# Layer 0 attention on head pairs in 64-row halves, with scores accumulated by key differences

### What does this kernel compute?

```python
# layer 0 attention; z is (2, 1024, 128), 16 heads of 64
q = z @ wq @ fcq_w + fcq_b
k = z @ wk @ fck_w + fck_b
v = z @ wv @ fcv_w + fcv_b
scores = jnp.einsum('bihd,bjhd->bhij', q, k) / sqrt(64)
attn = softmax(scores, axis=-1)
out = jnp.einsum('bhij,bjhd->bihd', attn, v)
return out.reshape(b, n, 1024) @ fco_w + fco_b
# then: x + attention; x + routed experts; layer 1 attention; layer 1 experts
```

### What does the change do?

- The unit is now two heads on one block of 512 queries: 16 groups `g` of 8 key tiles instead of 8 steps of 16 units. The two heads sit on rows 0 to 63 and 64 to 127, and each score product is one of 64 rows per head.
- A unit's scores take three terms (leading key x leading query, rest x leading, leading x rest), for two heads six products of 64 rows. For key tiles 0 and 1 two more, from `k_row` and `q_row`, add the maximum and the shift. For kt of 2 and up the products are with the difference of key tile kt and key tile kt-2, and are accumulated onto what the bank pair (`lane[kt % 2]`) holds; the maximum and the shift stay in it.
- Queries are made with two products for each pair of heads, not four.
- PSUM: two lanes of two banks for scores, one pair `look` for the looks, one bank `work` for all small units, one bank `pv`, in place of the ring of three pairs.
- Eight buffers for exponentials (one for each key tile) in place of four of twice the size. The first of the sums of each group goes to VectorE, the other six stay on GpSimd.
- The order is made by `group_of`: look, two scores, look, two value products; small units are put in at fixed places.
- Prologue: the products for the shift, the value weights and the output bias move into the opening of the attention, which makes the eight looks of group 0 and four of group 1.

```diff
-        pair = [... nc.psum_tensor(f"pair{i}", [P, 2, BLK], F32) for i in range(RING)]
+        work = ctx.enter_context(nc.psum_tensor("work", [P, BLK], F32))
+        look = ctx.enter_context(nc.psum_tensor("look", [P, 2, BLK], F32))
+        lane = [ctx.enter_context(nc.psum_tensor(f"lane{a}", [P, 2, BLK], F32)) for a in R2]
...
+def opening():
+
+    looks = [("s", 0, x) for x in range(LOOKS0)] + [("s", 1, x) for x in range(LOOKS_AHEAD)]
+    return ([("q", 0, 0), ("H", 0, 0), looks[0], ("q", 1, 0), looks[1], ("G", 0, 0)] + looks[2:4] + [("B", 0, 0)]
+            + looks[4:8] + [("M", 0, 0), looks[8], ("m", 0, 0)] + looks[9:])
+
+def group_of(g, i):
+
+    n, j = divmod(g, 2)
+    looks = [divmod(LOOKS0 * (g + 1) + LOOKS_AHEAD + 2 * i + a, LOOKS0) for a in range(2)]
+    looks = [("s",) + look for look in looks if look[0] < STEPS]
+    out = looks[0:1] + [("S", g, 2 * i), ("S", g, 2 * i + 1)]
+    if i == 1 and g < STEPS - 1:
+        out.append(("a", g, 1))
+    out += looks[1:2]
+    if i == 1 and g + 1 < STEPS:
+        out.append(("M", g + 1, 0))
+    if i == 0 and g + 2 < STEPS:
+        out.append(("q", g + 2, 0))
+    if i == 1 and j == 0 and n:
+        out.append(("l", n - 1, 0))
+    if i == 2 and g + 1 < STEPS:
+        out.append(("m", g + 1, 0))
+    if i == 2 and j == 0 and n:
+        out.append(("r", n - 1, 0))
+    if i == 0 and j == 1 and n:
+        out.append(("n", n - 1, 0))
+    if i == 1 and j == 1 and n:
+        out.append(("g", n - 1, 0))
...
+    for u in range(2 * i - VALUES_BEHIND, 2 * i + 2 - VALUES_BEHIND):
+        if NT * g + u >= 0:
+            out.append(("V",) + divmod(NT * g + u, NT))
+    return out
...
-                        for h in R2:
-                            buf = buffer("ST", at)[:, h, :]
-                            nc.tensor.matmul(buf, m.ak[:, keys], qq[n % 2][h][:, ts(j, BLK)], start=True, stop=False)
-                            ins = nc.tensor.matmul(buf, m.kb[:, keys], q2[n % 2][:, j, h, :],
-                                                   start=False, stop=True)
+                if at >= 2:
+
+                    pe.wait_ge(exp_done, at - 1)
+                keys = ts(kt, P)
+                buf = lane[kt % 2]
+                terms = [(step_lead, q_lead[g % 3]), (step_rest, q_lead[g % 3]), (step_lead, q_rest[g % 3])]
+                for i, (k, q) in enumerate(terms):
+                    for h in R2:
+                        rows = slice(D0 * h, D0 * (h + 1))
+                        ins = nc.tensor.matmul(buf[:, h, :], k[rows, keys], q[rows, :], start=(kt < 2 and i == 0),
+                                               stop=(kt >= 2 and i == 2), skip_group_check=True)
+                if kt < 2:
...
+                    for h in R2:
+                        rows = slice(D0 * h, D0 * (h + 1))
+                        ins = nc.tensor.matmul(buf[:, h, :], k_row[rows, :], q_row[g % 2][rows, :], start=False, stop=True,
+                                               skip_group_check=True)
...
+            def look_at(g, x):
+                if g or x:
+
+                    pe.wait_ge(look_read, LOOKS0 * g + x)
+                if x == 0:
+
+                    pe.wait_ge(q_led, g + 1)
+                for h in R2:
+                    rows = slice(D0 * h, D0 * (h + 1))
+                    ins = nc.tensor.matmul(look[:, h, :], q_lead[g % 3][rows, ts(x // 2, P)], m.k_lead[rows, ts(x % 2, BLK)],
+                                           start=True, stop=True)
+                ins.then_inc(look_filled, 1)
...
+            def largest(g, x):
+
+                v.wait_ge(look_filled, LOOKS0 * g + x + 1)
+                nc.vector.reduce_max(mx[g % 2][:, x % 2, :, x // 2], look[:, :, :], AX.X).then_inc(look_read, 1)
...
+            def first_sum(g):
+                n, j = divmod(g, 2)
+
+                v.wait_ge(exp_done, unit_of(g, 1) + 1)
...
+                nc.vector.tensor_tensor(psum_k[n % 2][:, j, :, :], prob[0][:, :, :], prob[1][:, :, :], ALU.add
+                                        ).then_inc(first_summed, 1)
```

More of the change, by code:

```diff
@@ L221, in _ @@
                 normalise_block(nc, m, j, xn_ready)
+            v.wait_ge(w_in, 16 * 3)
+            nc.vector.tensor_tensor(bqk[:, :], bq[:, :], bk[:, :], ALU.mult).then_inc(prod_ready, 1)
+            rest(0)
             split(0)
-            rest(0)
-            v.wait_ge(w_in, 16 * 7)
-            nc.vector.tensor_tensor(bqk[:, :], bq[:, :], bk[:, :], ALU.mult).then_inc(prod_ready, 1)
+            rest(1)
             split(1)
-            rest(1)
             split(2)
             v.wait_ge(tail_filled, 1)
[L232 to L239, removed]
+            for h in range(2):
+                half = slice(D0 * h, D0 * (h + 1))
+                nc.vector.tensor_copy(m.q_bias[half, :], wc[half, 2, h:H0:2])
+            nc.vector.tensor_copy(m.shift_c[:, :], wc[0:H0, 2, 32:33])
         @block.gpsimd
@@ L309, in small_products, with products @@
                     nc.tensor.matmul(wc[:, 2, 2 * p:2 * p + 2], fk[:, p, :], bq[:, 2 * p:2 * p + 2], start=True, stop=True)
[L310 to L326, removed]
+                nc.tensor.matmul(wc[0:H0, 2, 32:33], bqk[:, :], one[:, :], start=True, stop=True).then_inc(tail_filled, 1)
+            def products(a):
+                if a == 0:
+                    pe.wait_ge(prod_in, 32)
                 for p in groups[a]:
@@ L338, in _ @@
                 pe.wait_ge(xt_ready, j + 1)
-                def latents(n):
+                for n in range(2):
                     if j:
@@ L353, in _ @@
                 ins.then_inc(vlat_filled, 1)
-                latents(1)
+                products(j)
+            products(2)
             small_products()
[L356 to L364, removed]
 PIECE = 1024
@@ L374, in piece_of @@
     return n if 0 <= n < len(PIECES) else None
[L377 to L397, removed]
+STEPS = 2 * STEPS0
+LOOKS0 = 8
 AT_TURN, AT_LOGITS = QUADS0 + 1, QUADS0 + 2
@@ L400 @@
 STATISTICS_BEHIND = 8
[L401 to L417, removed]
-    return out
-def in_psum(units):
-    return [u for u in units if u[0] not in "rn"]
-FIRST_UNITS = step_units(True, False)
-def step_order(n):
-    return [u[1:] for u in step_script(n) if u[0] == "UNIT"]
-def first_of(n):
-    return len(in_psum(FIRST_UNITS)) + sum(len(in_psum(step_order(s))) for s in range(n))
-def place(n, unit):
-    if n < 0:
-        return in_psum(FIRST_UNITS).index(unit)
-    return first_of(n) + in_psum(step_order(n)).index(unit)
-RING = 3
-def ring_of_pairs():
-    tiles = [("UNIT", u) for u in range(len(in_psum(FIRST_UNITS)))]
-    for n in range(STEPS0):
-        for what, *rest in step_script(n):
-            if what == "ST":
-                tiles.append(("ST", 2 * NT * n + 2 * rest[0] + rest[1]))
-            elif what == "UNIT" and rest[0] not in "rn":
-                tiles.append(("UNIT", place(n, tuple(rest))))
-    return tiles + [("UNIT", first_of(STEPS0))]
-LAST_UNITS = [("l", 0)]
 LAST = STEPS0 - 1
@@ L461, with attention_order @@
 HALF = TPB
-def half_of(k):
-    return k // QUADS0
-def first_head(k):
-    return 4 * (k % QUADS0)
+VALUES_BEHIND = 2
+LOOKS_AHEAD = 4
+def opening():
[24 more added lines that the diff above has]
+        out.append(("g", n - 1, 0))
+    if i == 3 and (n, j) == (AT_TURN, 0):
+        out.append(("R", 0, 0))
+    if i == 3 and n == AT_LOGITS:
+        out.append((("X", "P")[j], 0, 0))
+    for u in range(2 * i - VALUES_BEHIND, 2 * i + 2 - VALUES_BEHIND):
+        if NT * g + u >= 0:
+            out.append(("V",) + divmod(NT * g + u, NT))
+    return out
+def attention_order():
+    out = opening()
+    for g in range(STEPS):
+        for i in range(NT // 2):
+            out += group_of(g, i)
+    return out + [("V", STEPS - 1, NT - 2), ("V", STEPS - 1, NT - 1), ("l", LAST, 0)]
 def l0_attention(nc, m, d):
@@ L495, in l0_attention @@
-        pair = [ctx.enter_context(nc.psum_tensor(f"pair{i}", [P, 2, BLK], F32)) for i in range(RING)]
-        tiles = ring_of_pairs()
-        turn = {tile: i for i, tile in enumerate(tiles)}
-        def buffer(kind, at):
-            return pair[turn[(kind, at)] % RING]
-        def await_buffer(pe, kind, at):
-            i = turn[(kind, at)]
-            if i >= RING:
-                before, count = tiles[i - RING]
-                pe.wait_ge(exp_done if before == "ST" else read, count + 1)
@@ L625, in _ @@
[L625 to L641 removed]
+            pool.wait_ge(step_led, 1)
@@ new lines, in _ @@
+            per = NT - 2
+            for g in range(STEPS - 1):
+                n, j = divmod(g, 2)
+                total = psum_k[n % 2][:, j, :, :]
+                for kt in range(2, NT):
+                    pool.wait_ge(exp_done, unit_of(g, kt) + 1)
+                    if kt == 2:
+                        pool.wait_ge(first_summed, g + 1)
+                    else:
+                        pool.wait_ge(summed, per * g + kt - 2)
```

(173 more changed lines are left out.)

584 lines of the change are left out of this document (235 added, 349 removed).

### What did one profiled run look like?

The page is one execution under the profiler, slowest core; times in us unless marked ns, Lnnn a source line. Parts: engine busy times, 40 slices in busy tenths (PEclk is TensorE's granted clock), DMA queues, the critical chain, the costliest instruction groups (busy, mean ns, idle before and its releaser), DMA issues. The chain is left out here.

```text
span 596.0 us, 7003 instructions; the slowest of 8 cores (582.2 to 596.0 us)
## 1 busy us (share of the span) xinstructions
PE 535.8 (90%) x2592; PEld 311.3 (52%) x2592; DVE 347.1 (58%) x551; ACT 269.9 (45%) x385; POOL 305.0 (51%) x174
## 2 busy tenths in 40 slices
PE   3966999999999999999999999887888477899998
PEld 3733546445545454463554455265653345555687
DVE  3477575867677748738738667256655476640222
ACT  2411537245436344362572455346462823453653
POOL 0040399599598797795894997033442002222000
PEclk9765999999999999999999999989989888995899
DMA  8010001101100100100100101051003938400000
GB/s 218 12 42 19 19 0 37 31 8 36 38 1 1 37 3 1 37 1 2 36 2 3 36 1 26 13 173 53 1 1 104 199 44 205 67 15 0 2 1 9
DMA packets 13357, 22.88 MB, mean 38 GB/s; under 512 B 5283, under 2 KB 8420, under 8 KB 13188
## 3 DMA queue, kind: packets, MB, share of 16 engines
q1 hardware_dynamic: 13324, 22.44, 15.1%
HBM read 17.44 MB, written 0.26 MB: 30 GB/s over the span
## 5 line engine op out<-in xcount | busy, mean ns | idle before, releaser
L640 POOL TENSOR_TENSOR psum_k<-psum_k,prob 128x1024 f32<-128x1024 f32 x88 | 218.4, 2518 | 53.7 <-ACT prob L694 53.4
L694 ACT ACTIVATE prob<-pair 128x1024 f32<-128x1024 f32 x128 | 122.6, 1026 | 162.2 <-PE pair L962 162.2
L753 DVE TENSOR_REDUCE mx<-pair 128x2 f32<-128x1024 f32 x128 | 148.2, 1214 | 22.4 <-PE pair L883 21.8
L934 PE MATMUL pv<-prob,c_all 128*64 128x512 f32 x512 | 125.0, 606 | 0.9 <-ACT ut L662 0.9
L961 PE MATMUL pair<-qq,ak 128*128 128x512 f32 x256 | 104.7, 409 | 0.5 <-DVE mx L753 0.2
L962 PE MATMUL pair<-q,kb 128*128 128x512 f32 x256 | 100.9, 394 | 0.0
L961 PEld LDWEIGHTS pair<-qq,ak 128*128 128x128 f32 x256 | 48.5, 189 | 32.4 <-issue 12.6
L934 PEld LDWEIGHTS pv<-prob,c_all 128*64 128x64 f32 x512 | 30.7, 136 | 60.1 <-issue 56.0
L881 PE MATMUL pair<-ak,qq 64*128 64x512 f32 x128 | 52.9, 484 | 7.3 <-DVE mx L753 5.8
L962 PEld LDWEIGHTS pair<-q,kb 128*128 128x128 f32 x256 | 48.4, 189 | 9.4
L881 PEld LDWEIGHTS pair<-ak,qq 64*128 64x128 f32 x128 | 22.6, 194 | 58.1 <-DVE mx L753 26.9
(11 more groups left out here) (301 smaller groups left out, 719.3 us busy)
## 6 DMA issues: line engine op xcount, KB each, us to landing
w_all<-in_experts SPq DMA_DIRECT2D x9, 512.0 KB, 8.1
rb<-scratch_sums SPq DMA_DIRECT2D x16, 256.0 KB
kk<-k_head SPq DMA_DIRECT2D x4, 512.0 KB, 6.9
whole<-in_experts SPq DMA_DIRECT2D x3, 512.0 KB, 3.6
kk<-kr SPq DMA_DIRECT2D x1, 1536.0 KB, 9.9
cs<-in_cs SPq DMA_DIRECT2D x1, 1024.0 KB, 7.5
hidden<-in_hidden SPq DMA_DIRECT2D x1, 768.0 KB, 9.0
fkb<-in_fkb SPq DMA_DIRECT2D x1, 520.0 KB, 7.7
```

Source lines behind the costliest of these rows:

```text
L640: nc.gpsimd.tensor_tensor(total[:, h, :], total[:, h, :], prob[kt % 4][:, h, :], ALU.add).then_inc(summed, 1)
L694: nc.scalar.activation(prob[kt % 4][:, :, ts(j, BLK)], buffer("ST", at)[:, :, :], ACT.Exp, scale=D0 ** -0.5).then_inc(exp_done, 1)
L753: nc.vector.reduce_max(mx[:, x % 2, t // TPB, :, t % TPB], buf[:, :, :], AX.X).then_inc(read, 1)
L934: ins = nc.tensor.matmul(pv[D0 * h:D0 * (h + 1), ts(j, BLK)], m.c_all[:, kt, :], prob[kt % 4][:, h, ts(j, BLK)], start=(kt == 0), stop=(kt ...
```

### What were the times without the change?

| what | value |
|---|---|
| time, three runs | 598.52 us median (589.15, 598.52, 636.45) |
| profiled execution, span of its slowest core | 596.0 us (cores 582.2 to 596.0) |
| TensorE busy over the span | 535.8 us (90%) |
| VectorE / ScalarE / GpSimd busy | 347.1 / 269.9 / 305.0 us |
| stretch 160 to 210 us: TensorE, VectorE, ScalarE, GpSimd busy | 50.00, 34.69, 24.12, 43.33 of 50.00 us, granted clock 1.00 |
| stretch 210 to 260 us | 49.49, 30.95, 20.34, 42.64 of 50.00 us, clock 1.00 |
| stretch 310 to 360 us | 48.57, 35.10, 23.45, 38.98 of 50.00 us, clock 1.00 |
| stretch 360 to 400 us | 35.14, 20.34, 15.87, 14.59 of 40.00 us, clock 0.96 |
| stretch 30 to 60 us | TensorE 20.74, VectorE 23.20 of 30.00 us, clock 0.56 |
| first instruction of the attention's block / first score product | 30.43 us / 59.01 us |

### Faster or slower?

The kernel now needs 3.0% less time.

| | before | after |
|---|---|---|
| median of the runs made side by side | 597.64 us | 576.11 us |
| ratio after / before, 95% interval | | 0.9703 [0.9649, 0.9757] |
| span of the profiled execution, slowest core | 596.0 us | 574.4 us |
| TensorE / VectorE / GpSimd busy | 535.8 / 347.1 / 305.0 us | 510.4 / 345.4 / 266.1 us |
| first score product, median of 8 cores | 57.6 us | 52.6 us |

The kernel got 3.0% faster. Of 14.5 us by which the attention ends earlier, 5.0 come from the opening and 8.4 from the main stretch (the medians do not add up exactly). Some 5 us more come from stages behind it whose code the diff does not touch.

A forecast was written before the change was run, and what follows sets the result against it. The prediction took the number of TensorE's product slots to set the attention's length. Slots 29 us and opening 6 us off, less 12 and 10 us given back by the look chain: 13 us off, 585 us, range 566 to 606.

The forecast's parts named there:

- Score slots: Attention's score products on TensorE: three slots a unit, four for two key tiles in eight; 416 instead of 512, 0.23 us each.
- Query slots: Query products on TensorE: 32 slots instead of 64, 0.23 us each, all counted on TensorE's path.
- The single look buffer: Attention's look chain: 1.85 us a turn, 0.2 us wait 56 times, 12 us; VectorE's other work delays looks, 10 us.
- The strongest way to the other side: Look chain, VectorE near 85% busy, stalls TensorE 3.5 us in each of 14 groups, 49 us; near 612 us; slower 0.15.
- The first sum on VectorE: VectorE in the attention's second half: about 2 us, among work pushing looks back about 0.7 us a group, 10 us.
- The opening: Before the first score: twelve looks instead of sixteen, value products hidden behind them, TensorE and VectorE taking turns; 6 us off.
- its other side: The slower outcome: look chain stalls end near 612 us, more if pauses lower the granted clock; slower 0.15.

### Why the prediction came out as it did

The forecast was 585 us (566 to 606), the time is 576.1 us, 3.0% less than before. The main cause in the attention is that TensorE's score products take fewer slots (a slot is the 0.23 us from one product's start to the next): 416 instead of 512, 125.9 us of TensorE's time before and 103.7 after. As the kernel stands this is worth 7.6 us: with the fourth slot put back into every unit the main stretch, from the first score product to the end of the row sums, took 325.9 us instead of 318.3, where the kernel before took 326.7. The slots are the whole gain of the main stretch but for 0.8 us. They are not the whole gain of the kernel: the opening brought 5.0 us and the stages behind the attention some 5 us, and with the fourth slot back the kernel still took 0.9797 of the time before (0.9703 with three). The direction and the idea held, but several terms of the sum were mis-sized, in both directions.

**Score slots, 96 fewer of 0.23 us, 22 us: held.** Looks are the products of 64 rows from which VectorE takes the maximum. With VectorE reading only half of each look, so that looks held nobody, the kernel before took 323.9 us for the main stretch and the changed one 302.4, and putting the 96 slots back into the latter brought 19.1 us. That TensorE's time for scores fell by just 22.2 us is partly luck: 4.5 of the 103.7 us are delay ahead of looks (99.2 with half looks), and before, the scores' 125.9 us held 8 us beyond their 512 slots, where the kernel with four slots and half looks has 3 (120.4 us).

**Query slots, 32 fewer, 7 us: this step failed.** They brought 1.5 us to the main stretch. Part of them was never in it: of the query products there were 48 before and 28 after, the others lie in the opening. And of the 20 gone, 4.6 us by slots, most came back: before, four ran in a row on full 128 rows (11.1 us over 12 such units, 0.92 us each, four slots); now two stand alone between a look on row halves and the values, and take 0.67 us from 210.43 to 211.10 for what should be 0.46. Slots were counted where changes from one kind of product to the next count as well: before the change a look started 0.23 us behind the look at 208.63, and the values 0.33 us behind that second look (TensorE's timeline, core 0, before and then after):

```profile
208.86 0.39 PE L881 MATMUL pair<-ak,qq 64*128 64x512 f32 x1
209.19 2.79 PE L934 MATMUL pv<-prob,c_all 128*64 128x512 f32 x12
```

```profile
210.43 0.73 PE L846 MATMUL work<-aq,w_all 128*128 128x512 f32 x2
211.10 1.94 PE L902 MATMUL pv<-prob,c_all 128*64 128x512 f32 x8
```

The Trainium skill, TensorEngine Tiling (Array Packing), Key Properties, says that a change of the tiling mode drains TensorE; the trace agrees, by these 0.33 us against 0.23.

**The single look buffer gives time back, 12 us for the turns and 10 us for VectorE's other work: right in kind, too large in sum.** Halving VectorE's reading took 15.9 us off the main stretch; before the change it took 2.8 off. So the change's own loss is 13 us, not 22. A turn (look, VectorE's read, the next look may start) was put at 1.85 us and is 1.82 (looks at 203.84 and 205.66 us), but six slots behind a look fall short of it by 0.1 us and not by 0.2; groups with eight slots reach the look after 2.14 us and wait for nothing. The same loss explains why putting a fourth slot back into every unit made the attention only 7.5 us longer: the slots filled the look's turn. The strongest way to the other side, VectorE near 85% busy and 49 us of stalls, did not come: VectorE was busy for 71% (204.8 of 290 us, 60 to 350 us, core 0).

**The first sum on VectorE, priced at 2 us and put among what pushes looks back: this step failed.** It took 1.22 us; the row it was priced from (1.93 us) comes from a stretch in which GpSimd was adding for 43 of 50 us. With it moved back to GpSimd the main stretch was 2.2 us longer, not up to 10 shorter.

**The opening, 6 us: the size held, in part by luck.** The first score came 5.0 us earlier, from 57.6 to 52.6 (medians of the cores). Twelve looks instead of sixteen saved nothing: VectorE's first to last took 18.2 us before and 26.8 after, in turns of up to 2.12 us. What made up for it is that products of the prologue moved in between the looks, so that VectorE's first look starts at 25.1 instead of 35.2 us, and that the first score follows the last look after 0.65 instead of 4.3 us. The prediction named the turns and the products hidden behind looks, but priced neither.

**Not in the sum, the clock:** the prediction named pauses that lower the granted clock only on its other side. Before the change no core fell below 1.00 in the main stretch. After it, every core fell to 0.50 (1.2 GHz) once at 351 to 358 us, behind a wait of TensorE for VectorE's normalisation, and four cores already at 329 to 334 us, behind a wait for a look. These four took 319.4 to 319.6 us for the main stretch, the other four 316.7 to 317.2. With the first sum on GpSimd seven of the eight cores had no such fall, and 320.5 us all the same.

```profile
354.89 3.61 PE L962 MATMUL work<-on,g_all 128*128 128x512 f32 x4 [2.38 <-DVE on L802]
```

**Not in the sum, the stages behind:** layer 1's attention, from its first product to the first of the last stage, took 98.9 us instead of 102.8 (mean of eight cores), with VectorE and ScalarE busy for the same time (52.5 and 48.5 against 52.8 and 48.3 us) and the granted clock at 0.903 instead of 0.875. The kernel before with half looks had 102.8 us at 0.877 there, and four variants of the changed kernel 97.6 to 98.9 us at 0.905 to 0.924. The time goes with the clock in these rows; why the changed kernel is granted more of it in a stage whose code is the same was not tested and stays open.

So the main stretch got 21.5 us shorter with the looks out of the way (323.9 to 302.4), the looks cost it 13.1 more than before (15.9 against 2.8), and 8.4 stay; with 5 in the opening and some 5 behind the attention that is about 18 us, 3.0%, where the forecast had 13 us.

### What carries over to other kernels?

Count what a shorter chain of products saves between two visits to a shared buffer, not over the stage: where the buffer's turn (product, hand over, VectorE's read, hand over) is longer than what is left between the visits, slots saved turn into waiting. Here 14 of 22 us went that way. Before pricing an operation of VectorE from a row, look at what GpSimd does at that time in the row and in the new place. And an operation that stands alone between others of another shape costs more than its slots, as the queries did (0.67 us for two slots).

### What did the runs show of the hardware that was not expected?

- Products on the two row halves started in pairs even when kernel.py gave three on one half before three on the other: 577.1 us against 576.1 (one run), and the same four starts 0.23 us apart. The Trainium skill, TensorE: Matmul & The Clock Gate, The mechanism, has products start and end in program order. The built program keeps the order of kernel.py, so for products on different row halves this run shows otherwise, and the measurement decides.
- VectorE's operation on two SBUF tiles of 128x1024 took 1.22 us while GpSimd added nothing. With the first sum back on GpSimd it took 1.96 to 2.48 us, in part beside GpSimd's sums, and before the change 1.2 to 2.7 us beside them. The Trainium skill, GPSIMD Engine Reference, Specifications, says that the two share their SBUF interface when VectorE reads two SBUF inputs; the trace agrees. Even one of 128x32 took 1.98 us beside a sum of GpSimd, and with the rows ahead of it held up a look (timelines of VectorE, GpSimd and TensorE, after, core 0):

```profile
324.80 2.35 DVE L824 TENSOR_TENSOR early_x<-whole,early_x 128x512 fp32r<-128x512 f32 x1
...
327.50 1.98 DVE L1026 TENSOR_TENSOR lg<-lg,col 128x32 f32<-128x32 f32 x1
329.41 1.21 DVE L700 TENSOR_REDUCE mx<-look 128x2 f32<-128x1024 f32 x1
```

```profile
327.06 2.38 POOL L572 TENSOR_TENSOR psum_k<-psum_k,prob 128x1024 f32<-128x1024 f32 x1 [0.45 <-POOL psum_k L572]
```

```profile
330.68 0.62 PE L859 MATMUL look<-k_lead,q_lead 64*128 64x512 f32 x2 [1.94 <-DVE mx L700]
331.22 3.46 PE L902 MATMUL pv<-prob,c_all 128*64 128x512 f32 x8
334.61 0.49 PE L859 MATMUL look<-k_lead,q_lead 64*128 64x512 f32 x2
```

- A single wait of 1.94 us cost 1.5 us more behind it: the eight value products took 3.46 us instead of 1.94, with the granted clock at 0.50 from 331 to 334 us (1.2 GHz, the lower of the two levels) and at 1.00 from 320 to 328 us. On another core (core 2) the same wait, 1.92 us, was followed by no such drop, so it depends on more than the wait.
